# Moving VectorE's one-hot marks, rests and low sums in a software-pipelined graph-network kernel

**Trace summary.** One profiled execution on the slowest core, in us unless ns is written; L12 is line 12 of the kernel. 1 busy time (PEld: TensorE's weight loads), 2 busy tenths in 40 slices (PEclk: granted clock), 3 DMA queues, 4 the chain that ended last, 5 costly groups with the idle time before them and its releaser, 6 DMA issues.

```text
span 942.2 us, 19484 instructions
## 1 busy us (share of the span) xinstructions
PE 891.5 (95%) x5446; PEld 745.3 (79%) x5446; DVE 846.0 (90%) x2353; ACT 688.5 (73%) x1376; POOL 472.2 (50%) x502
## 2 busy tenths in 40 slices
PE   4879999999999999999999999999999999999986
PEld 3658888888888888888888888888888888888764
DVE  5978999999999999999999999999999999999744
ACT  1457787777877777778777787787887887777663
POOL 7745455545645545555554554654564555452000
PEclk8989999999999999999999999999999999999987
DMA  7245666665766675675666566666666567566451
GB/s 221 79 125 167 202 208 189 216 202 181 212 197 190 191 223 194 190 219 188 191 209 208 179 212 199 194 197 209 201 196 213 189 190 219 192 184 207 152 148 48
DMA packets 128212, 177.40 MB, mean 188 GB/s; under 512 B 19680, under 2 KB 71648, under 8 KB 128096
## 3 DMA queue, kind: packets, MB, share of 16 engines
q1 hardware_dynamic: 115552, 150.36, 49.5%
q0 software_dynamic: 12544, 25.72, 10.3%
HBM read 130.54 MB, written 45.46 MB: 187 GB/s over the span
## 4 chain that ended last, share of the span: by engine, by line
PE 52%; DVE 23%; ACT 11%; issue 9%; DMA 3%; SPq 1%; POOL 1%; DVEq 0%; ACTq 0%; POOLq 0%
PE l_ps L552 27%; PE l_ps L557 14%; PE agg_ps L517 4%; ACT hid_hi L710 4%; DVE lo L887 4%; DVE rel L898 3%; DVE hid_lo L905 3%; ACT hid L704 3%; DVE hot L930 3%; DVE lo L881 3%; DVE lo L892 3%; PE l_ps L575 3%; ACT hi L677 2%; PE l_ps L579 2%; PE l_ps L576 2%
## 5 line engine op out<-in xcount | busy, mean ns | idle before, releaser
L422 POOL DMA_INDIRECT gath<-in_x,src_all x196 | 209.3, 1068 | 52.5 <-issue 37.9
L422 POOL DMA_INDIRECT gath<-in_x,dst_all x196 | 195.4, 997 | 60.5 <-issue 60.5
L438 POOL TENSOR_TENSOR ea_lo<-ea_in,ea_hi 128x512 fp32r<-128x512 f32 x45 | 58.3, 1296 | 273.7 <-DVE lo L892 273.7
L718 ACT ACTIVATE h<-xin,shift,rs 128x128 f32<-128x128 f32 x392 | 165.5, 486 | 0.0
L704 ACT ACTIVATE hid<-l_ps,b1n 128x512 f32<-128x512 f32 x196 | 133.5, 682 | 42.5 <-PE l_ps L557 42.5
L552 PE MATMUL l_ps<-hi,w1n_hi 128*128 128x512 f32 x392 | 155.8, 398 | 1.3 <-ACT hid L704 1.3
L905 DVE TENSOR_TENSOR hid_lo<-hid,hid_hi 128x512 fp32r<-128x512 f32 x196 | 130.2, 687 | 28.5 <-ACT hid_hi L710 28.5
L552 PE MATMUL l_ps<-hi,w1n_lo 128*128 128x512 f32 x392 | 155.2, 396 | 0.0
L557 PE MATMUL l_ps<-lo,w1n_hi 128*128 128x512 f32 x392 | 123.1, 395 | 0.0
L710 ACT ACTIVATE hid_hi<-hid 128x512 fp32r<-128x512 f32 x196 | 117.6, 627 | 0.0
L874 DVE TENSOR_SCALAR h<-gath,rs,shift 128x128 f32<-128x128 f32 x392 | 105.4, 361 | 2.0 <-DVE shift L865 0.3
(11 more groups left out here) (105 smaller groups left out, 1847.3 us busy)
## 6 DMA issues: line engine op xcount, KB each, us to landing
win<-rel_rows SPq DMA_DIRECT2D x392, 98.0 KB
xin<-in_x_tiles SPq DMA_DIRECT2D x98, 256.0 KB, 5.8
xt<-in_x_turned SPq DMA_DIRECT2D x98, 256.0 KB, 5.4
out<-res SPq DMA_DIRECT2D x98, 256.0 KB, 2.7
rel_rows<-rel_row SPq DMA_DIRECT2D x49, 392.0 KB, 2.4
ea_in<-in_ea_t SPq DMA_DIRECT2D x49, 256.0 KB, 3.4
gath<-in_x,src_all POOLq DMA_INDIRECT x196, 5.5
gath<-in_x,dst_all POOLq DMA_INDIRECT x196, 5.5
```

The costliest lines, as they stand in the source:

```text
L422: nc.gpsimd.indirect_dma_start(gath[b][:, s, k, :], None, x, bass.IndirectOffsetOnAxis(ap=idx[:, e * T + k:e * T + k + 1], axis=0)).then_i ...
L718: last = nc.scalar.activation(h[r][:, k, :], xin[r][j % 3][:, k, :], ACT.Identity, bias=shift[j % 2][:, b:b + 1], scale=rs[j % 2][:, b:b + 1])
```

**Timings so far.**

| what | value |
|---|---|
| median time | 942.14 us |
| profiled execution: its own time, and its span | 944.39 us, 942.2 us |
| busy share of the span: TensorE, VectorE, ScalarE, GpSimd | 95%, 90%, 73%, 50% |
| stretch 300 to 500 us: busy TensorE, VectorE, ScalarE | 196.63, 188.09, 155.70 us of 200 |
| granted TensorE clock, 300 to 500 us | 1.00 |
| granted TensorE clock, 896 to 914 and 914 to 931 us (tail) | 0.81, 0.80 |
| chain of waits, by engine | PE 52%, DVE 23%, ACT 11%, issue 9%, DMA 3% |
| VectorE waits for window loads, whole run | 3.0 us in 5 waits |
| TensorE waits for marks (L517 on L930), whole run | 22.9 us in 49 waits |

**Task.**

```python
h = jnp.maximum(_layernorm(x, axis=-1), 0.0)
# h: objects; edge_attr_128: relations; src: senders; dst: receivers
rel_inputs = jnp.concatenate([objects[senders], objects[receivers], relations], axis=-1)
rel_effects = _mlp(rel_inputs, re_w1, re_b1, re_w2, re_b2)       # 384 -> 256 -> 128
agg_effects = jax.ops.segment_sum(rel_effects, receivers, num_segments=objects.shape[0])
effect_inputs = jnp.concatenate([objects, agg_effects], axis=-1)
updated_objects = _mlp(effect_inputs, ea_w1, ea_b1, ea_w2, ea_b2) # 256 -> 256 -> 128
return x + updated_objects
```

**Modification.**

- Queue (`sync`): the table values of both tiles of step j + 2 are read ahead, where only those of r = 1 were; the pair steps do so too.
- GpSimd: a joint step's start waits for `rel_low_set` of the last edge group, where it waited for the second tile's low sums.
- ScalarE: in joint steps `high_features(2)` moves between `edge_highs` and `edge_mids`. Pair steps get a new order, in which the two halves of the hidden layer alternate with their high parts and `high_nodes(1)` comes earlier.
- VectorE, joint steps: both marks in a row ahead of `low_hidden`; `node_results(1)` moves ahead of `edge_rests`; `low_features(2)` stands between `edge_rests` and `edge_lows`; `low_sums(2)` moves to the next step, after the statistics. Pair steps: both marks and the first `low_hidden(2)` earlier, `invert` after `node_results`.

```diff
@@ sync, joint_step
-                if j + 2 < NJ:
-                    ahead[1, j + 2] = begins_of(1, j + 2)
+                for r in (1, 2):
+                    if j + 2 < NJ:
+                        ahead[r, j + 2] = begins_of(r, j + 2)
@@ sync, pair_step
+                for r in (1, 2):
+                    if fast and j + 2 < NJ:
+                        ahead[r, j + 2] = begins_of(r, j + 2)
@@ gpsimd, joint_step
-                pool.wait_ge(agg_lo_set, tile_no(2, j) + 1)
+                pool.wait_ge(rel_low_set, e)
@@ scalar, joint_step
                 edge_highs(e, True)
+                if more:
+                    high_features(2, j + 1)
                 edge_mids(e)
                 if more:
-                    high_nodes(2, j + 1, True)
+                    high_sums(2, j + 1, True)
@@ scalar, pair_step
+                hidden_turned(1, j, turn, 0)
                 if j + 2 < NJ:
                     deviations(stats_turn(j + 2, fast), None, j + 2)
-                hidden_turned(1, j, turn, 0)
+                high_hidden(1, j, turn, 0, before_node(1, j, fast))
                 hidden_turned(1, j, turn, 1)
-                for c in range(C):
-                    high_hidden(1, j, turn, c, before_node(1, j, fast))
-                if more:
-                    normalise(2, j + 1, fast)
+                high_hidden(1, j, turn, 1, before_node(1, j, fast))
+                if more:
+                    normalise(2, j + 1, fast, range(0, 1))
                 hidden_turned(2, j, turn + 1, 0)
+                high_hidden(2, j, turn + 1, 0, before_node(2, j, fast))
+                if more:
+                    normalise(2, j + 1, fast, range(1, 2))
                 hidden_turned(2, j, turn + 1, 1)
-                for c in range(C):
-                    high_hidden(2, j, turn + 1, c, before_node(2, j, fast))
-                if more:
-                    for r in (1, 2):
-                        high_nodes(r, j + 1, fast)
+                if more:
+                    high_nodes(1, j + 1, fast)
+                high_hidden(2, j, turn + 1, 1, before_node(2, j, fast))
+                if more:
+                    normalise(2, j + 1, fast, range(2, T))
+                    high_nodes(2, j + 1, fast)
@@ vector, joint_step
                 if j > 0:
                     node_results(2, j - 1, True)
+                low_sums(2, j)
                 invert(*what)
                 if e + 1 < EG:
                     normalise_edges(e + 1, range(T))
-                if more:
-                    mark(1, j + 1)
+                mark(1, j + 1)
+                mark(2, j + 1)
                 low_hidden(1, j)
                 low_hidden(2, j, range(0, 1))
-                if more:
-                    low_nodes(1, j + 1)
+                low_nodes(1, j + 1)
                 low_hidden(2, j, range(1, C))
                 if e + 1 < EG:
                     low_edges(e + 1)
                 edge_results(e, True)
-                if more:
-                    mark(2, j + 1)
+                node_results(1, j, True)
                 edge_rests(e)
-                node_results(1, j, True)
+                low_features(2, j + 1)
                 edge_lows(e)
-                if more:
-                    low_nodes(2, j + 1)
+                if e == EG - 1:
+                    low_sums(2, j + 1)
@@ vector, pair_step
-                    prepare(stats_turn(j + 2, fast), None, j + 2)
+                    (statistics, totals, squares, spreads: the same calls, written out)
                 if j > 0:
                     node_results(2, j - 1, fast)
+                if j + 2 < NJ:
+                    invert(*what)
                 low_hidden(1, j)
-                if more:
-                    (mark if fast else mark_all)(1, j + 1)
+                if more and fast:
+                    mark(1, j + 1)
+                    mark(2, j + 1)
+                low_hidden(2, j, range(0, 1))
+                if more:
...
                     low_nodes(1, j + 1)
+                low_hidden(2, j, range(1, C))
                 node_results(1, j, fast)
-                low_hidden(2, j)
-                if more:
-                    (mark if fast else mark_all)(2, j + 1)
+                if more:
...
                     low_nodes(2, j + 1)
```

More of the change, by code:

```diff
@@ L1049, in edge_step @@
                 edge_lows(e)
-                if last and fast:
-                    low_sums(2, 0)
             def low_nodes(r, j):
@@ L1095, in pair_step @@
                 if j + 2 < NJ:
-                    prepare(stats_turn(j + 2, fast), None, j + 2)
+                    what = (stats_turn(j + 2, fast), None, j + 2)
+                    statistics(*what)
+                    totals(*what)
+                    squares(*what)
+                    spreads(*what)
                 if j > 0:
                     node_results(2, j - 1, fast)
+                if j + 2 < NJ:
+                    invert(*what)
                 low_hidden(1, j)
+                if more and fast:
+                    mark(1, j + 1)
+                    mark(2, j + 1)
+                low_hidden(2, j, range(0, 1))
                 if more:
-                    (mark if fast else mark_all)(1, j + 1)
+                    if not fast:
+                        mark_all(1, j + 1)
                     low_nodes(1, j + 1)
+                low_hidden(2, j, range(1, C))
                 node_results(1, j, fast)
-                low_hidden(2, j)
                 if more:
-                    (mark if fast else mark_all)(2, j + 1)
+                    if not fast:
+                        mark_all(2, j + 1)
                     low_nodes(2, j + 1)
```

**Outcome.** Change in run time: +3.5%.

The changed kernel takes 976.38 us (median of 4 runs, 969.41 to 978.04) against 941.97 us before: a ratio of 1.035, with a 95% interval of 1.0299 to 1.0401. It is slower by 34 us.

What follows compares the result with a forecast made beforehand. The prediction took TensorE to bound the joint steps, held there by the wait for the second tile's mark. From 942 us it took 16 us for joint steps and 8 us for the tail, giving 918; it said 919 us, range 908 to 933.

Steps and rivals of the forecast that it cites:

- TensorE's hole before the second segment sum: Joint steps: the second tile's segment sum waits for its mark; an earlier mark gains 0.35 us a step, about 16 us.
- A second mark fits into VectorE's two short waits: Joint steps, behind the first mark: VectorE's 0.42 and 0.29 us waits for ScalarE swallow the second mark's 0.60 us.
- The second mark can run 8.5 us after the store: Joint steps: last window issue starts 6.0 us after the effects' store; an estimated 2.5 us to landing lets the mark run.
- Thirteen VectorE operations and waits for ScalarE: Joint steps, from second mark to next store: thirteen VectorE operations at 0.60 us each and a little waiting for ScalarE.
- A loop of 17.2 us just under a step of 17.6 us: Joint steps: store, windows, marks and VectorE operations back to store take about 17.2 us, under the new step's 17.6 us.
- the first mark ran 8.17 us after the store, without waiting: Joint steps of the kernel before: first mark 8.17 us after the store, set beside 8.5 us for the second mark.
- The tail, about 8 us: Last steps: early marks save some 4 us in each of two; with last step and ScalarE order, about 8 us net.
- The named way to the other side: Joint steps: window 2 lands 1.5 us later under DMA load, an 18.4 us loop sets the step: about 952 us; slower 0.08.

**Why the prediction was wrong.**

The forecast was 919 us, with a range of 908 to 933 us and 0.87 for faster. The measured median is 976.38 us against 941.97 us.

The main cause is one call. With VectorE's second mark directly behind the first, VectorE stops in its program order until the second tile's windows have landed, and everything that leads to the next store of edge effects stands behind it. The windows can't be loaded before that store has landed. So store, landing, eight issues, landing, mark and thirteen further VectorE operations became a loop of 19.0 us that sets the step, where TensorE had set it at 17.97 us. With that call alone put back the kernel took 932.77 us. With all engine orders kept, but windows that did not need the last store and were loaded ahead of it, it took 912.26 us. The kernel before, given only the two marks in a row and the table reads ahead, took 981.0 us.

Point by point:

- *TensorE's hole before the second segment sum, 0.35 us a step, about 16 us.* The hole was there and a little larger: with the windows loaded ahead of the store the step is 17.53 us, 0.44 us less than before, near the 0.45 us by which the second segment sum started later behind its transposes than the first (0.88 against 0.43 us). That kernel is 30 us faster than the one before, tail included. The gain was real but not to be had while the loop is longer than the step.
- *A second mark fits into VectorE's two short waits.* Right as to VectorE's time: with the windows loaded ahead of the store both marks take 1.29 us back to back, and TensorE is busy 750.00 of 750 us.
- *The second mark can run 8.5 us after the store, as the sum of 6.0 us to the last window issue and an estimated 2.5 us to landing.* This is the step that failed. The median is 10.14 us. The last issue starts 6.3 us after the store (the eight stand 0.53 us apart, not 0.48), and from it to landing it takes 3.75 us in the step measured in detail: 1.3 us more than estimated. The prediction gives no row for its 2.5 us. The kernel before does show about that value, 2.4 us in the median, but with the table reads spreading the eight issues over 5.9 us. With the reads gone the issues took 3.7 us and the landing 3.4 us, and 3.8 us in the kernel with the one call put back. So with the table read ahead the last issue came 2.2 us earlier and the landing only 0.9 to 1.0 us, where the prediction booked the gain whole. No run changed the spacing of the issues alone, so how much of the longer landing it makes stays open. Other traffic has a part in the long landing: moving the transfers issued behind the windows some 5 us later brought the kernel from 976.38 to 956.33 us.
- *Thirteen VectorE operations and waits for ScalarE, 8.7 us (the 17.2 us of the loop less 8.5).* Measured 8.90 us, nearly right.
- *A loop of 17.2 us just under a step of 17.6 us.* The loop is 19.0 us. Slack of 0.4 us was taken as enough for a sum of which one term, the landing, was an estimate taken unchanged into a denser stretch of issues. The bound "the first mark ran 8.17 us after the store, without waiting" said nothing on the second tile's windows: in the kernel before their last issue ended only at 416.75 us, after that mark, and their own mark ran 15.1 us after the store (422.88 against 407.80 us), so their landing ended no wait there and stands in no list of waits. Only the DMA completion events of that trace tell it, 11.1 us after the store.
- *The tail, about 8 us.* Right in mechanism and somewhat more: from the last store of edge effects to the end it took 39.1 us against 50.5 us, 11.4 us gained, with the granted clock at 0.99 to 1.00 where it had been 0.80 to 0.81.
- *The named way to the other side* (windows 1.5 us later, a loop of 18.4 us, 952 us) is what happened: they were 1.6 us later than forecast. It was given a chance of 0.08, and it was priced too low by a slip in the sum: 17.2 and 1.5 us are 18.7 us, not 18.4, which by the same working (0.7 us in 46 steps, less 8 us) gives about 968 us. The measured loop of 19.0 us is 0.3 us longer than that.

**What to carry to other kernels.**

An early operation on an in-order engine moves its wait onto everything behind it. Before moving one up, find when its data lands, not when it ran; and if nothing waited for that data in the trace before, no wait tells its landing, and it has to be read from the DMA completion events. A landing read there holds for the spacing of issues that it came with: here the last issue came 2.2 us earlier after the store, and the landing only some 1 us. When the moved operation and the producer of its data stand on the same engine, add up the whole way round (producer, store, issues, landing, consumer, back to the producer), take the landing from the same stage under the same traffic, and ask for more slack than the spread of that landing: here 8.9 to 10.6 us from store to mark, with a median of 10.1 us.

**What the runs showed of the hardware that was not expected.**

A window load of 98 KB, the last of eight on one queue, landed 3.75 us after its issue in a joint step; in two steps of the kernel whose other loads were moved some 5 us later it landed in 2.77 and 3.46 us. In the median it took 2.4 us where the eight issues took 5.9 us, and 3.4 and 3.8 us in two kernels where they took 3.7 us. The store of 392 KB, four times the size, landed in 2.4 us in the median of the 49 stores of the changed kernel (2.4 to 3.3 us). The Trainium skill, "DMA: Bandwidth & Descriptors", section "Anatomy of one DMA — SWDGE (gpsimd) path", gives some 2 us of fixed cost for each DMA on the software path plus the bytes at the fabric's rate. These transfers go by the hardware queue, so it doesn't strictly apply; if it did, about 2.2 us would be the estimate for a window load, and the measured 3.75 us is well above it, while the median of 2.4 us in the kernel before is near it.

The steps became uneven as well: 17.95 to 17.99 us in nearly all steps before, 17.86 to 19.45 us after, because a loop that runs through landings takes over their spread.
